# Copying an attention unit's turned weights out of PSUM in two groups instead of three

**Profile.** One profiled execution on the slowest core, in us unless ns is written; L12 is line 12 of the kernel. 1 busy time (PEld: TensorE's weight loads), 2 busy tenths in 40 slices (PEclk: granted clock), 3 DMA queues, 4 the chain that ended last, 5 costly groups with the idle time before them and its releaser, 6 DMA issues. The chain is left out here.

```text
span 2733.1 us, 39678 instructions
## 1 busy us (share of the span) xinstructions
PE 2417.6 (88%) x15177; PEld 1604.3 (59%) x15177; DVE 1685.1 (62%) x3197; ACT 1050.0 (38%) x1761; POOL 66.8 (2%) x105
## 2 busy tenths in 40 slices
PE   3699969796778899999987988997899989999988
PEld 1344434364334455555544658986766579997655
DVE  7767544433433567777877648765544269996377
ACT  3333320212121333333333426654534257775244
POOL 0000000110000000000000000000000000000000
PEclk7899989898889999999988999998899989999999
DMA  1111120303010222222132006523400056662031
GB/s 59 41 61 41 61 94 0 132 0 119 1 62 0 107 78 93 81 69 100 39 120 90 9 1 220 174 68 126 149 20 1 1 183 231 229 223 97 1 120 40
DMA packets 57742, 228.28 MB, mean 84 GB/s; under 512 B 6725, under 2 KB 9265, under 8 KB 57450
## 3 DMA queue, kind: packets, MB, share of 16 engines
q1 hardware_dynamic: 54522, 211.83, 21.8%
q0 software_dynamic: 3056, 14.19, 1.6%
HBM read 204.28 MB, written 21.72 MB: 83 GB/s over the span
## 5 line engine op out<-in xcount | busy, mean ns | idle before, releaser
L1501 PE MATMUL ps<-feat,t3a_pt_hi 128*128 128x128 f32 x1600 | 195.9, 279 | 0.0
L1501 PEld LDWEIGHTS ps<-feat,t3a_pt_hi 128*128 128x128 f32 x1600 | 189.3, 196 | 0.0
L391 PE MATMUL ps<-hot_src,hot_dst 128*128 128x512 f16 (+1 forms) x612 | 122.9, 352 | 46.9 <-DVE hot_src L283 46.9
L1503 PE MATMUL ps<-slots,t1a_pt_hi 128*128 128x512 f16 x400 | 151.9, 380 | 0.0
L1504 PE MATMUL ps<-slots,t1a_pt_hi 128*128 128x512 f16 x400 | 151.7, 379 | 0.0
L1505 PE MATMUL ps<-slots,t1a_pt_lo 128*128 128x512 f16 x400 | 151.6, 379 | 0.0
L1501 PE MATMUL ps<-feat,t2a_pt_hi 128*128 128x192 f32 x800 | 138.5, 329 | 0.0
L1543 ACT ACTIVATE t3a_pt_hi<-ps 128x512 f32<-128x512 f32 (+1 forms) x240 | 109.2, 527 | 61.5 <-PE ps L1482 60.8
L1501 PEld LDWEIGHTS ps<-feat,t2a_pt_hi 128*128 128x128 f32 x800 | 131.0, 192 | 0.0
L1567 DVE SCALAR_TENSOR_TENSOR t3a_logit<-t3a_s_row,t3a_d_most,t3a_s_row_fifth 128x1280 f32<-128x1280 f32 x80 | 123.8, 1547 | 2.2 <-PE ps L1482 1.4
L391 PEld LDWEIGHTS ps<-hot_src,hot_dst 128*128 128x128 f16 x612 | 52.6, 99 | 116.6 <-DVE hot_src L283 77.7
(11 more groups left out here) (425 smaller groups left out, 5918.9 us busy)
## 6 DMA issues: line engine op xcount, KB each, us to landing
t3a_logc<-bare_d SPq DMA_DIRECT2D x80, 640.0 KB, 3.9
t1a_logc<-logc_d SPq DMA_DIRECT2D x40, 640.0 KB, 3.8
t2a_logc<-logc_d SPq DMA_DIRECT2D x40, 640.0 KB, 3.9
t2b_logc<-logc_d SPq DMA_DIRECT2D x20, 640.0 KB, 4.7
bare_d<-logs SPq DMA_DIRECT2D x10, 640.0 KB, 2.9
logc_d<-logs SPq DMA_DIRECT2D x10, 640.0 KB, 4.4
t1b_logc<-logc_d SPq DMA_DIRECT2D x10, 640.0 KB, 5.9
t3b_logc<-bare_d SPq DMA_DIRECT2D x10, 640.0 KB, 5.1
```

The lines of the kernel that those rows point to most:

```text
L391: mm = pe.matmul(ps[:, a:z], hot_dst[:, k], hot_src[:, k, a:z], start=False, stop=False, skip_group_check=True)
L1501: mm = pe.matmul(into, self.pt_hi[:, r, k], self.part_hi(k, h, a, z), start=first, stop=last)
L1503: pe.matmul(into, self.pt_hi[:, r, k], self.part_hi(k, h, a, z), start=first, stop=False)
```

**Old kernel.**

- time, median of 3 runs: 2726.02 us (2725.01 to 2727.26)
- profiled execution, its own time: 2734.81 us
- its span: 2733.1 us
- TensorE busy: 2417.6 us (88%)
- VectorE busy: 1685.1 us (62%)
- ScalarE busy: 1050.0 us (38%)
- granted TensorE clock, mean: 0.938

**Task.**

```python
e = leaky_relu(a_src[src] + a_dst[dst], 0.2)
m = segment_max(e, dst, num_segments=n)
ex = exp(e - m[dst])
denom = segment_sum(ex, dst, num_segments=n)
alpha = ex / (denom[dst] + EPS)
msg = alpha[:, :, None] * h[src]
out = segment_sum(msg, dst, num_segments=n)
```

**Change tried.** The ten blocks of a unit were handled in three groups, (0, 4), (4, 8), (8, 10), one for each bank of PSUM that they touch. Now there are two, (0, 4) and (4, 10). All loops over the groups follow: the semaphores of TensorE's turn, ScalarE's copies (512 and 768 columns, where it was 512, 512 and 256) and VectorE's subtractions of the low halves. The second group spans the second bank and half of the third. It holds for all six attention stages.

```diff
-        GROUPS = [(k, min(k + BANK // P, T)) for k in range(0, T, BANK // P)]
+        GROUPS = [(0, BANK // P), (BANK // P, T)]
         NG = len(GROUPS)
         ACC0, TURN_X, OUT_X = 3, 5, 6
```

**Predicted.** The prediction took the turn, copies and exponentials in the eight-head stage to bound the pace at 3.52 us a unit; 60 units x 0.10 us made 6 us slower, from 2726 to 2732 us, range 2725 to 2738.

**After the run.** About level: a run takes 0.24% more time than it did.

| | before | after |
|---|---|---|
| time, median of 8 runs each | 2727.40 us (2725.01 to 2731.23) | 2733.18 us (2730.39 to 2738.99) |
| span of the profiled execution | 2733.1 us | 2728.7 us |

The ratio is 1.0024 (95% interval 1.0013 to 1.0035): 5.8 us slower by the medians. The profiled execution of before happened to be longer than any of its timed runs, so the two spans can't be subtracted; the stages have to be compared one by one.

What follows compares the result with a forecast made beforehand.

Steps and rivals of the forecast that it cites:

- 60 units: Of the eight-head stage's 80 units, those left after the last ten and about eight more; 60 x 0.10 us = 6 us slower.
- a ring without slack: In the third layer's eight-head stage, turn, copies and exponentials release one another without a gap, 3.52 us a unit.
- VectorE's round: Strongest case for not slower: VectorE's steps set the eight-head stage's 3.52 us, time stays at 2726 us; within 0.2%: 0.45.
- a start of a copy: ScalarE's copies out of PSUM: three starts share 0.19 us, about 0.06 us each, and one of them goes.
- the ring would grow by 0.06 to 0.13 us: Eight-head stage: second copy waits for the tenth block; turn to exponentials takes 2.07 to 2.14 us, where it was 2.01 us.
- the sum: The forecast slowdown of the whole kernel: 60 units x 0.10 us = 6 us, all from the eight-head stage.
- the first layer's long sums: In the first layer, sums keep TensorE busy far longer per unit and hide the chain; the change can't act there.

**Why the prediction was right, and where its sizes were off.**

The prediction was 2732 us; the change measured 2733.18 us against 2727.40 us, and 2729.39 us against 2727.61 us when it was measured again. The direction and the cause were right. That the time fitted so closely was luck, as the sizes below show.

**The main cause.** In t3a, the attention stage with eight heads and 80 units, a unit's period went from 3.52 to 3.55 us, because the second copy out of PSUM now waits for the tenth turned block. With the wait alone, all three copies kept, the period was 3.615 us; with two groups in that stage alone it was 3.555 us and the kernel took 2.5 us more; with two groups in all other stages it was 3.52 us again. About 60 units at 0.035 us are 2.1 us, which is what the stage grew by in the trace (360.8 to 362.9 us). Counted from the last turn of the stage ahead, three profiles with three copies there have 467.7 to 468.1 us and three with two 469.6 to 469.8 us: 1.5 to 2.1 us.

**That the turn, the copies and the exponentials close a ring without slack,** each releasing the next until the exponentials release the next turn, was right to 0.01 us. With VectorE's round shortened by 0.14 us, by leaving one of the ten blocks out of its first step, the period fell only from 3.52 to 3.507 us. VectorE's own round of steps, which the prediction gave as the reason why the time might not rise, did set the old pace, but it could hide just that 0.01 us.

**That a start of a copy costs about 0.06 us** was right: the kernel with the wait alone (3.615 us) and the change (3.555 us) differ by one start and the width of the copies. The trace has 592 ns for 512 columns and 378 ns for 256, hence 0.84 ns a column. The Trainium skill, "ScalarE: Activation LUTs", section "What ACT_TABLE_LOAD costs", gives 0.833 ns a column and an overlap of about 93 ns between instructions issued back to back; the trace agrees with the first, and with the second to within 10 ns (copies of 592 ns lasted 1.36 us as a chain of 592, 592 and 378).

**That the ring would grow by 0.06 to 0.13 us was too much**, and this is the term that was mis-sized. The second copy came about 0.6 us after the first, not 0.62 to 0.69 us, so that the exponentials start 2.05 us after the turn, where it was 2.01 us and 2.07 to 2.14 us were forecast. The ring itself grew from 3.507 to 3.555 us, and 0.01 us of that was hidden, because VectorE's round had held the old period at 3.52 us: 0.035 us are left, a third of the 0.10 us that were put into the sum. The 60 units were counted rightly. The sum should have been about 2 us for this term, not 6.

**What the sum lacked** are two smaller terms. Behind that stage the same work took 53.7 us instead of 52.1 us, since the 20 matmuls that spread the scores for the last attention ran for the most part at the lower level of TensorE's clock (1.2 GHz): over these matmuls the granted clock is 0.58 of full speed, where it was 1.00. The timeline before, and after:

```profile
2600.55 2.47 PE L1465 MATMUL ps<-ident,scores 128*128 128x128 f32 x20 [1.96 <-PEq L56]
```

```profile
2594.54 4.10 PE L1465 MATMUL ps<-ident,scores 128*128 128x128 f32 x20 [1.96 <-PEq L56]
```

TensorE had been idle for the same 1.96 us ahead of them in both, and took 1.63 us longer. All four profiles in which that stage had the longer ring show 4.1 us here, with two groups in that stage alone too, and all four others 2.47 us, with two groups everywhere else too; why the longer ring goes with the lower level isn't shown.

The second term is in t1b, the one-head stage with split weights, where the prediction held that the first layer's long sums hide the chain. It takes 159.5 to 159.6 us in three profiles with two groups there and 158.8 to 159.1 us in four with three copies. 0.2 us come back in the stretch behind it, so that 0.3 to 0.6 us stay. In all three TensorE waits six times for normalised rows that VectorE writes for the next layer, 3.6 us in total, and in all four just once, 2.5 to 2.7 us. With a single group everywhere but in the eight-head stage these waits come to 7.9 us, t1b takes 166.6 us and the kernel 8.2 us more than before. So the long sums did not hide all of it in t1b; which of VectorE's steps the grouping delays there isn't shown.

**Why the time fitted all the same.** About 1.8 us in the eight-head stage, 1.6 us behind it and some 0.4 us in t1b make 3.8 us that the traces show. The 5.8 us of the first measurement stood at a mean granted clock of 0.9390, where 51 runs of the kernel before stand at 0.9412; the repetition of the change, at 0.9406, was 1.8 us slower. All 19 runs of the change have a median of 2732.2 us against 2727.5 us of those 51. Of this difference of 4.7 us some 1.4 us go with the clock, by an estimate: a straight line through those 51 runs gives 1.1 us for 0.001 of the mean clock, and the 19 runs stand 0.0012 lower. The 3.3 us that are left are near the 3.8 us of the traces. The predicted 2732 us was thus met by luck, with one term three times too large, two others missing and a low clock in the first runs. Which part of the spread between 1.8 and 5.8 us is chance beyond the clock remains open; the direction does not, since the intervals of both measurements lie above 1 (1.0013 to 1.0035, and 1.0001 to 1.0023).

**What to carry to other kernels.**

Merging two copies out of PSUM saves one start, but moves the release of the first of them to the end of the merged group; in a chain of engines that closes without slack, as here, it is the end of the last copy that counts, so look first whether the source is complete anyway or the chain has slack. A chain and one engine's own round that agree to 0.01 us are no reason to expect that a longer step is hidden: shorten one of them in an experiment and see what the period falls to. For differences of a few microseconds in a long kernel compare the period of a stage in the traces, and then the granted clocks of the runs, before trusting the medians. And take a wait for the cause of a longer stage only when profiles without the change lack it: the wait before t1b's second turn was 2.5 to 2.6 us with two groups, and just as long in a profile with three.

**What the runs showed of the hardware.**

The time went with the granted clock by more than the change made: 51 single runs of the kernel before had a mean clock of 0.938 to 0.944 and took from 2722.1 to 2731.4 us, on the whole longer the lower the clock, by about 1.1 us for 0.001. Within one stage, t2b, two profiles lie 6.3 us apart (213.5 us at 0.88, 207.2 us at 0.92) with the same instructions of TensorE. After the same idle time of 1.96 us the same 20 matmuls took 2.47 us at a granted clock of 1.00 and 4.10 us at 0.58. One ScalarE copy over a bank and a half of PSUM (768 columns, 810 ns on average) ran at the rate of the narrow ones: it took 213 ns more than a copy of 512 columns, 0.83 ns a column.
